# Opening pieces of a graph layer kernel: four split blocks and four single blocks

**Profiler page.** How to read it: one execution, slowest core, us unless ns; L and a number is a source line. 1 busy time by engine, 2 the same in 40 slices (tenths; PEclk the granted TensorE clock), 3 DMA queues, 4 the chain that set the end, 5 groups by cost and what they waited for, 6 DMA issues and landing times.

```text
span 113.4 us, 1325 instructions; the slowest of 8 cores (111.8 to 113.4 us)
## 1 busy us (share of the span) xinstructions
PE 104.9 (92%) x484; PEld 86.3 (76%) x484; DVE 52.2 (46%) x64; ACT 40.7 (36%) x38; POOL 6.1 (5%) x8
## 2 busy tenths in 40 slices
PE   4998997799999999999999999999999999999910
PEld 3786884688888888888888888888888888888900
DVE  0314906845860778038774352617000222267961
ACT  4205637356606480066824233342000222212360
POOL 0000000000000004950000000000000000000000
PEclk9999999999999999999999999999999999999995
DMA  0989999999999999999998300000000000000224
GB/s 35 248 228 325 316 292 335 335 352 259 376 335 296 291 326 301 312 338 358 324 338 298 159 9 0 6 0 3 0 0 0 0 0 0 0 6 0 92 92 185
DMA packets 4662, 20.33 MB, mean 179 GB/s; under 512 B 432, under 2 KB 560, under 8 KB 2864
## 3 DMA queue, kind: packets, MB, share of 16 engines
q1 hardware_dynamic: 4656, 20.25, 56.0%
HBM read 19.20 MB, written 1.05 MB: 179 GB/s over the span
## 4 chain that ended last, share of the span: by engine, by line
PE 77%; DMA 11%; DVE 4%; SPq 2%; ACT 2%; issue 1%; DVEq 0%; ACTq 0%
PE agg L389 23%; PE agg L390 23%; PE agg L391 23%; DMA raw<-operands 11%; PE acc L390 3%; PE acc L389 3%; PE acc L391 3%; DVE lo L285 2%; ACT hi L229 2%; SPq L183 1%; DVE normal L380 0%; SPq L181 0%; DVE std L338 0%; SPq L180 0%; DVE rstd L343 0%
## 5 line engine op out<-in xcount | busy, mean ns | idle before, releaser
L285 DVE TENSOR_TENSOR lo<-raw,hi 128x2048 fp32r<-128x2048 f32 x14 | 32.1, 2292 | 30.8 <-ACT hi L229 30.8
L389 PE MATMUL agg<-hi 128*128 128x512 f32 x112 | 43.7, 390 | 1.4 <-DVE lo L285 1.4
L391 PE MATMUL agg<-hi,lo 128*128 128x512 f32 x112 | 43.6, 389 | 0.0
L390 PE MATMUL agg<-lo,hi 128*128 128x512 f32 x112 | 43.6, 389 | 0.0
L229 ACT ACTIVATE hi<-raw 128x2048 fp32r<-128x2048 f32 x14 | 26.9, 1918 | 34.7 <-DMA raw<-operands 21.7
L389 PEld LDWEIGHTS agg<-hi 128*128 128x128 f32 x112 | 21.0, 188 | 6.2 <-issue 1.8
L391 PEld LDWEIGHTS agg<-hi,lo 128*128 128x128 f32 x112 | 21.0, 188 | 4.4
L390 PEld LDWEIGHTS agg<-lo,hi 128*128 128x128 f32 x112 | 21.0, 188 | 4.3
L297 DVE TENSOR_TENSOR agg_lo<-agg,agg_hi 128x512 fp32r<-128x512 f32 x4 | 2.8, 692 | 16.1 <-ACT agg_hi L244 16.1
L244 ACT ACTIVATE agg_hi<-agg 128x512 fp32r<-128x512 f32 x4 | 2.4, 597 | 18.1 <-PE agg L391 18.1
L209 POOL TENSOR_TENSOR residual<-residual,bias_all 128x512 f32<-128x512 f32 x4 | 5.9, 1506 | 43.3 <-DMA residual<-x_rows 43.3
(11 more groups left out here) (46 smaller groups left out, 52.2 us busy)
## 6 DMA issues: line engine op xcount, KB each, us to landing
raw<-operands SPq DMA_DIRECT2D x14, 1024.0 KB, 19.9
raw<-operands SPq DMA_DIRECT2D x3, 512.0 KB, 8.3
w_raw<-weight SPq DMA_DIRECT2D x1, 1024.0 KB, 19.8
residual<-x_rows SPq DMA_DIRECT2D x1, 1024.0 KB, 22.5
out<-normal SPq DMA_DIRECT2D x4, 256.0 KB, 2.0
raw<-operands SPq DMA_DIRECT2D x2, 256.0 KB, 2.9
bias_all<-bias SPq DMA_DIRECT2D x1, 256.0 KB, 19.3
eye_raw<-identity SPq DMA_DIRECT2D x1, 64.0 KB, 22.2
```

Source lines behind the costliest of these rows:

```text
L285: nc.vector.tensor_tensor(lo[:, part], raw[:, source], hi[:, part].bitcast(FP32), ALU.subtract).then_inc(lo_ready, 1)
L389: nc.tensor.matmul(target, left_hi, right_hi, start=start, stop=False)
L390: nc.tensor.matmul(target, left_hi, right_lo, start=False, stop=False)
L391: return nc.tensor.matmul(target, left_lo, right_hi, start=False, stop=stop)
```

**Starting point.**

| what | value |
|---|---|
| time, median of 3 runs | 114.68 us (114.63 to 114.85) |
| time of the profiled execution | 114.97 us |
| its span, slowest core (all cores) | 113.4 us (111.8 to 113.4) |
| busy: TensorE, VectorE, ScalarE, GpSimd | 104.9, 52.2, 40.7, 6.1 us |
| mean granted TensorE clock, cores | 0.987 to 0.998 |
| read from HBM by the core | 19.20 MB |
| issue to landing of a 256 KB, 512 KB, 1024 KB load of operands | 2.9, 8.3, 19.9 us |

**Task.**

```python
support = jnp.matmul(x, weight)          # x 4096x512, weight 512x512
output = jnp.matmul(adj, support)        # adj 4096x4096
x = _layernorm(x + output + bias, axis=-1)
```

**Patch.** Blocks 4 to 7 are four pieces of one block each (before: two pieces of two). They go through the path of the later pieces: one load, one hi, one lo. Blocks 0 to 3 are each laid out in `operands` as block 0 was, x and then adj as 256 KB that lie together, and are loaded by two transfers. adj_hi of blocks 1 to 3 moves from ScalarE to VectorE, as in block 0. The numbers behind which the weight and the residual are loaded count two pieces more and so name the same blocks.

```diff
-SINGLES = 2 * KB
+OPENING = 2 * KB
+SINGLES = 4 * KB
...
-WEIGHT_AFTER = 10
-RESIDUAL_AFTER = 13
+WEIGHT_AFTER = 12
+RESIDUAL_AFTER = 15
...
-                if i == 0:
-                    sp.dma_start(raw[:, 0, X], first_block[X]).then_inc(first_x_landed, DMA)
-                    sp.dma_start(raw[:, 0, ADJ], first_block[ADJ]).then_inc(landed[0], DMA)
+                if i < OPENING:
+                    sp.dma_start(raw[:, i, X], opening_blocks[:, i, X]).then_inc(opening_x_landed[i], DMA)
+                    sp.dma_start(raw[:, i, ADJ], opening_blocks[:, i, ADJ]).then_inc(landed[i], DMA)
                 elif i < SINGLES:
-                    sp.dma_start(raw[:, i], single_blocks[:, i - 1]).then_inc(landed[i], DMA)
+                    sp.dma_start(raw[:, i], single_blocks[:, i - OPENING]).then_inc(landed[i], DMA)
...
-                if i < SINGLES:
-                    act.wait_ge(first_x_landed if i == 0 else landed[i], DMA)
+                if i < OPENING:
+                    act.wait_ge(opening_x_landed[i], DMA)
                     nc.scalar.activation(hi[:, i, X], raw[:, i, X], ACT.Copy).then_inc(x_hi_ready, 1)
-                    if i > 0:
-                        nc.scalar.activation(hi[:, i, ADJ], raw[:, i, ADJ], ACT.Copy).then_inc(adj_hi_ready, 1)
...
-                if i < SINGLES:
-                    if i == 0:
-
-                        dve.wait_ge(landed[0], DMA)
-                        nc.vector.tensor_copy(hi[:, 0, ADJ], raw[:, 0, ADJ]).then_inc(first_adj_hi_ready, 1)
-
+                if i < OPENING:
+                    dve.wait_ge(landed[i], DMA)
+                    nc.vector.tensor_copy(hi[:, i, ADJ], raw[:, i, ADJ]).then_inc(adj_hi_ready, 1)
                     dve.wait_ge(x_hi_ready, i + 1)
...
-            for i, (k, _) in enumerate(PIECES[:SINGLES]):
+            for i, (k, _) in enumerate(PIECES[:OPENING]):
                 pe.wait_ge(x_hi_ready, i + 1)
-                if i == 0:
-                    pe.wait_ge(first_adj_hi_ready, 1)
-                else:
-                    pe.wait_ge(adj_hi_ready, i)
+                pe.wait_ge(adj_hi_ready, i + 1)
```

More of the change, by code:

```diff
@@ L73, in build_program @@
     out = nc.dram_tensor("out", [ROWS, FEATURES], FP32, kind="ExternalOutput").ap()
-    first_block = operands[0:P].rearrange("p (s j) -> (p s) j", s=2).rearrange("(s p) j -> s p j", s=2)
-    single_blocks = operands[P:SINGLES * P].rearrange("(k p) (s j) -> p k s j", p=P, s=2)
+    opening_blocks = operands[0:OPENING * P].rearrange("p (s j) -> (p s) j", s=2).rearrange("(k s p) j -> p k s j", s=2, p=P)
+    single_blocks = operands[OPENING * P:SINGLES * P].rearrange("(k p) (s j) -> p k s j", p=P, s=2)
     double_blocks = operands[SINGLES * P:].rearrange("(c p b) (s j) -> p c b s j", p=P, b=KB, s=2)
@@ L117, in build_program @@
         acc = ctx.enter_context(nc.psum_tensor("acc", [P, TILES, FEATURES], FP32))
-        first_x_landed = sem("first_x_landed")
+        opening_x_landed = [sem(f"opening_x_landed{i}") for i in range(OPENING)]
         landed = [sem(f"landed{i}") for i in range(len(PIECES))]
@@ L133, in build_program @@
         x_lo_ready = sem("x_lo_ready")
-        first_adj_hi_ready = sem("first_adj_hi_ready")
         adj_hi_ready = sem("adj_hi_ready")
@@ L174, in _ @@
                     before = piece_of(behind - 1 - RAW_BLOCKS)
-                    if before < SINGLES:
+                    if before < OPENING:
                         sp.wait_ge(adj_lo_ready, before + 1)
                     else:
-                        sp.wait_ge(lo_ready, before - SINGLES + 1)
-                if i == 0:
-                    sp.dma_start(raw[:, 0, X], first_block[X]).then_inc(first_x_landed, DMA)
-                    sp.dma_start(raw[:, 0, ADJ], first_block[ADJ]).then_inc(landed[0], DMA)
+                        sp.wait_ge(lo_ready, before - OPENING + 1)
+                if i < OPENING:
+                    sp.dma_start(raw[:, i, X], opening_blocks[:, i, X]).then_inc(opening_x_landed[i], DMA)
+                    sp.dma_start(raw[:, i, ADJ], opening_blocks[:, i, ADJ]).then_inc(landed[i], DMA)
                 elif i < SINGLES:
-                    sp.dma_start(raw[:, i], single_blocks[:, i - 1]).then_inc(landed[i], DMA)
+                    sp.dma_start(raw[:, i], single_blocks[:, i - OPENING]).then_inc(landed[i], DMA)
                 else:
@@ L276, in _ @@
                                             ALU.subtract).then_inc(x_lo_ready, 1)
-                    if i == 0:
-                        dve.wait_ge(first_adj_hi_ready, 1)
-                    else:
-                        dve.wait_ge(adj_hi_ready, i)
+                    dve.wait_ge(adj_hi_ready, i + 1)
                     nc.vector.tensor_tensor(lo[:, i, ADJ], raw[:, i, ADJ], hi[:, i, ADJ].bitcast(FP32),
@@ L283, in _ @@
                 else:
-                    dve.wait_ge(hi_ready, i - SINGLES + 1)
+                    dve.wait_ge(hi_ready, i - OPENING + 1)
                     nc.vector.tensor_tensor(lo[:, part], raw[:, source], hi[:, part].bitcast(FP32),
@@ L403, in _ @@
                 nc.tensor.matmul(acc[:, 0, 0:WARM_COLUMNS], zeros[:, 0:P], zeros[:], start=True, stop=True)
-            pe.wait_ge(first_x_landed, DMA)
+            pe.wait_ge(opening_x_landed[0], DMA)
             for _ in range(WARM_AFTER_X):
                 nc.tensor.matmul(acc[:, 0, 0:WARM_COLUMNS], zeros[:, 0:P], zeros[:], start=True, stop=True)
-            for i, (k, _) in enumerate(PIECES[:SINGLES]):
+            for i, (k, _) in enumerate(PIECES[:OPENING]):
                 pe.wait_ge(x_hi_ready, i + 1)
-                if i == 0:
-                    pe.wait_ge(first_adj_hi_ready, 1)
-                else:
-                    pe.wait_ge(adj_hi_ready, i)
+                pe.wait_ge(adj_hi_ready, i + 1)
                 for f in range(FBLOCKS):
@@ L423, in _ @@
                 last.then_inc(pieces_multiplied, 1)
-            for i, piece in enumerate(PIECES[SINGLES:MAIN_PIECES], SINGLES):
-                pe.wait_ge(lo_ready, i - SINGLES + 1)
+            for i, piece in enumerate(PIECES[OPENING:MAIN_PIECES], OPENING):
+                pe.wait_ge(lo_ready, i - OPENING + 1)
                 for f in range(FBLOCKS):
@@ L461, in laid_out @@
     pairs = np.stack([x, adj_rows.T], axis=1)
-    first = pairs[:P].transpose(1, 0, 2).reshape(P, PAIR)
-    return np.ascontiguousarray(np.concatenate([first, pairs[P:].reshape(NODES - P, PAIR)]))
+    opening = pairs[:OPENING * P].reshape(OPENING, P, 2, FEATURES).transpose(0, 2, 1, 3).reshape(OPENING * P, PAIR)
+    return np.ascontiguousarray(np.concatenate([opening, pairs[OPENING * P:].reshape(NODES - OPENING * P, PAIR)]))
 def kernel(x, adj, L0_gnn_weight, L0_gnn_bias):
```

**Forecast.** The prediction took TensorE to bound the kernel; removing 0.32 us before block 1, 1.41 us before block 4 and 0.2 us of unpipelined starts gave 1.9 us, taken as 1.8, so 112.9 us, range 112.3 to 113.9.

**Effect.** Change in run time: -0.82%.

| what | before | after |
|---|---|---|
| time, median of 5 runs | 114.68 us (114.63 to 115.36) | 113.93 us (113.67 to 114.00) |
| time of the profiled execution | 114.97 us | 113.92 us |
| its span, slowest core (all cores) | 113.4 us (111.8 to 113.4) | 112.4 us (111.1 to 112.4) |
| ratio after to before, 95% interval | | 0.9918 (0.9888 to 0.9947) |

The account below looks back on a forecast made before the run.

Parts of the forecast that it names:

- the predicted 1.8: Whole kernel: predicted gain in us, taken from a sum of 1.9 because other cores may have smaller gaps.
- TensorE is the bound: From 20.50 us TensorE waits for nothing until aggregation ends; only its losses between first real matmul and then can be gained.
- The late start of block 1: TensorE, free at about 10.35 us, starts block 1 at 10.67; with adj_hi made by VectorE, the 0.32 us goes.
- The wait of 1.41 us for the pair: TensorE, done with block 3 at 19.09 us, starts blocks 4 and 5 at 20.50; with block 4 alone, this goes.
- 2.2 us were predicted: Block 4 alone: half the pair's ScalarE and VectorE time, some 2.2 us, so ready at 18.3 even if landed at 16.04.
- Three more issues before block 4: Load queue: three added issues, 0.46 us each, shouldn't delay bytes much, the queue being many microseconds ahead of its landings.
- The 0.2 us more: TensorE behind gaps: some 0.2 us more comes back because a matmul behind a gap starts unpipelined.
- The sum: Gaps before blocks 1 and 4 plus unpipelined starts: 0.32 + 1.41 + 0.2 = 1.9 us, taken as 1.8.
- The allowance for this: All cores: others may have smaller gaps and the slowest sets the time, so 1.9 us was taken as 1.8.
- The way to a slower kernel: Opening loads: block 1 lands 2.5 us later than 9.37, TensorE stands about 2 us, kernel takes 115.1 us; slower: 0.07.

Follow-up runs that it names:

- run 42: Not a label but part of "run 42 times": the kernel before, unchanged, run 42 times beside the experiments, 114.0 to 115.7 us.

**Why the kernel got faster, and why by less than predicted.**

**The main cause.** Before, the slowest core was set by the pair of blocks 4 and 5: landed, rounded by ScalarE (1.92 us) and subtracted by VectorE (2.29 us) as one piece, it let TensorE start block 4 at 20.50 us on core 6 after 1.41 us of idleness. Core 6 of the kernel before:

```profile
7.34 1.17 PE L416 MATMUL agg<-hi 128*128 128x512 f32 x4
...
18.06 2.29 DVE L285 TENSOR_TENSOR lo<-raw,hi 128x2048 fp32r<-128x2048 f32 x1 [3.89 <-ACT hi L229]
```

As single pieces, block 4 is ready at 15.8 us on the slowest core, and TensorE never waits. With only blocks 4 to 7 made single, the kernel took 113.86 us, against 113.93 us with the whole change and 114.60 us for the kernel before beside it. That is the whole gain. With only the opening split and the pairs kept, the kernel took 114.30 us, and no difference to the kernel before is shown (ratio 0.9995, 0.9954 to 1.0036).

**Why only 0.75 us of the predicted 1.8.** TensorE opens every execution with matmuls on zeros, 28 and then ten more once x of block 0 has landed. With the wait for the pair gone, a core's time runs straight from their end: its span is the start of its first real matmul plus 103.9 to 104.1 us, on every core. How long the matmuls on zeros take differs from core to core, since they start at half rate (211 ns each) and go over to full rate (101 ns) at a time that differs. On the slowest cores of the changed kernel all 28 of the first group ran at half rate, the first real matmul came at 8.53 us, and the span was 8.53 + 103.9 = 112.4 us. The runs with another number in the first group show that this is the limit after the change, and was not before:

| matmuls on zeros in the first group | kernel before | changed kernel |
|---|---|---|
| 18 | 114.60 us | 112.77 us |
| 28 (as they are) | 114.68 us | 113.93 us |
| 38 | 115.09 us | 114.98 us |

(The kernel before as it is was measured again beside the others: 114.58 us beside 18, 114.60 us beside 38.) In the changed kernel ten of them are worth 1.05 to 1.16 us, in the kernel before nothing (18 for 28) to 0.5 us (38 for 28, which its interval, 0.9994 to 1.0062, does not tell from nothing). With 18, the change is worth 1.83 us; with 38, 0.11 us.

Here the Trainium skill bears on the trace ("TensorE: Matmul & The Clock Gate", Part 1: The HAM clock gate): the array starts at 1.2 GHz and goes to 2.4 GHz once it has been busy, and the moment of the change differs between runs of one kernel, because the watching is not tied to the kernel's start. The Trainium skill puts that difference at ±500 ns. The trace agrees on the two levels, 211 ns and then 101 ns per 256 columns, and on a moment that moves, with first real matmuls from 6.94 us to 8.53 us on the cores of the two kernels. It does not agree on the size, and the measurement decides: in one execution of the kernel before, the first 28 took 4.33 us on core 5 and 5.88 us on core 1. At 211 and 101 ns each, that is an estimated 14 slow ones on core 5 against 28 on core 1, and so some 3 us between the two moments.

Point by point:

- *TensorE is the bound, and what it loses before block 4 is what the change can give, shifting everything behind it as one.* Right: span minus block 4 start is 92.8 to 93.2 us on every core of both kernels.
- *The late start of block 1, 0.32 us, goes.* It went, but was worth nothing: such a gap stood only on cores 5 and 6 of the kernel before, which had ended their zeros early (first real matmuls at 6.94 and 7.34 us). With the opening left as it was, the kernel took 113.86 us, no more than with it split.
- *The wait of 1.41 us for the pair goes.* Right, and so is the reason. Block 4 landed between 13.4 and 16.0 us. Alone, block 4 needed 2.4 us from landing to ready, for which 2.2 us were predicted. Where it came last, core 0, it was ready at 18.41 (17.18 + 1.23) and TensorE free for it at 18.73, so the margin is there, if only 0.3 us.

```profile
16.02 1.06 ACT L227 ACTIVATE hi<-raw 128x1024 fp32r<-128x1024 f32 x1 [4.42 <-DMA raw<-operands]
...
17.18 2.46 DVE L277 TENSOR_TENSOR lo<-raw,hi 128x1024 fp32r<-128x1024 f32 x2 [2.50 <-ACT hi L227]
...
18.73 0.39 PE L381 MATMUL agg<-hi 128*128 128x512 f32 x1
```

(Timeline of core 0 of the changed kernel. The VectorE row holds two pieces without a gap, 1.23 us each.)

- *Three more issues before block 4 delay nothing.* Right for TensorE: the issue of block 4 went from 3.38 to 4.80 us, and no core of the changed kernel waits for a load.
- *The 0.2 us more for matmuls that start unpipelined behind a gap.* Too small: core 6 of the kernel before took 13.16 us from its first real matmul to block 4, and the changed kernel takes 11.0 us on every core. Core 6 so lost 2.16 us, 0.43 us more than its two idle times.
- *The sum, 0.32 + 1.41 + 0.2 us on core 6, lowered to 1.8 us because other cores may have smaller gaps.* This is the step that failed, and not by the gaps of core 6, which were worth even more than said. The gain was summed on the slowest core of the kernel before, which was slow because its pair came late, while its zeros ended early (first real matmul at 7.34 us). Once the pair no longer decides, that core need not be the slowest, and the next limit is the core with the latest end of zeros. Core 1 of the kernel before had it in the same trace: first real matmul at 8.49 us, hardly any gap, span 112.8 us, so 112.4 to 112.5 us without any wait (8.49 + 103.9). The allowance for this was 0.1 us; measured, the slowest core's block 4 start moved from 20.50 to 19.53 us, 0.97 us. With the 1.5 us by which a time exceeds its span here, the floor gives 113.9 to 114.0 us. The sum was also taken from an execution of 114.97 us and subtracted from the median of 114.68 us: between the two profiled executions the gain is 1.05 us (114.97 to 113.92), between the medians 0.75 us.
- *The forecast, 112.9 us, and its range, 112.3 to 113.9 us.* The median of 113.93 us lies 0.03 us above its upper end: the missing floor made the whole range low.
- *The way to a slower kernel, loads so late that TensorE stands for 2 us at block 1.* Not met: no core of the changed kernel waits at block 1.

What stays open: whether the split opening gives anything at all (alone it took 0.9995 of the kernel before, 0.9954 to 1.0036), and whether still fewer matmuls on zeros would be better; fewer than 18 were not tried. With 18 the three cores whose real matmuls began earliest (5.99 to 6.07 us) ended 104.2 to 104.5 us later, not 103.9, so waits for block 1, whose adj landed at 8.4 to 8.8 us, already held them back by 0.3 to 0.6 us; their spans of 110.2 to 110.5 us show where the next limit lies, below the 111.2 us of the slowest core. How much the pair's landing time differs between executions, and what moves it, is not known either.

**What to carry to other kernels.**

Where the slowest of several cores sets the time, the worth of a removed wait is not the wait on the slowest core. Work out for each core the end that it would have without the wait, and take the latest of them: another core, limited by something else, may already stand there. And a fixed run of warm-up work that hides behind a wait becomes the critical path when the wait goes; it is then to be cut with the change that removes the wait (here 0.75 us grew to 1.83 us).

**What the runs showed of the hardware.**

The moment at which TensorE goes from 211 ns to 101 ns per 256 columns differs between the cores of one execution so much that the same 28 matmuls, begun at 1.60 us on each, end 1.55 us apart (the next group starts at 5.93 us on core 5 and 7.48 us on core 1 of the kernel before), while the granted clock says 1.00 from 1.6 to 9 us on both. The slowest of eight cores sat near the latest case in nearly every execution: the slowest spans of the five executions of the changed kernel were 112.4, 112.4, 112.4, 112.4 and 112.1 us, and those of the ten with the single pieces alone 112.1 to 112.5 us.

Closing the wait also made the times steadier. The kernel before, run 42 times beside the experiments, gave 114.0 to 115.7 us; the changed kernel gave 113.67 to 114.00 us in five executions, and the one with single pieces alone 113.68 to 114.02 us in ten.
